# One PSUM accumulation bank moved from the general tiles to the score tiles of a decoder layer

### What does this kernel compute?

```python
x = x + self_attention(layernorm(x), w_qkv, w_proj, b_proj)   # softmax(q k^T / sqrt(8) + log_bias) v, then w_proj
x = x + cross_attention(layernorm(x), ctx, ...)               # q from x; k, v from the normed context (2, 154, 96)
logits = relu(x @ rw1 + rb1) @ rw2 + rb2                      # router, 128 -> 512 -> 8
vals, ids = top_k(logits, 2); probs = softmax(vals)
h = relu(x @ ew1[e] + eb1[e])                                 # each expert e: 128 -> 512 -> 128
x = x + sum over the chosen e of probs[e] * (h @ ew2[e] + eb2[e])
```

### What was edited?

Both counts are constants from which the banks, their semaphores and every wait are made. The plan, the instructions and their order on each engine stay.

```diff
-NB = 3
-NS = 3
+NB = 2
+NS = 4
```

### What does the profiler show before the change?

One profiled execution on the slowest core, in us unless ns is written; L12 is line 12 of the kernel. 1 busy time (PEld: TensorE's weight loads), 2 busy tenths in 40 slices (PEclk: granted clock), 3 DMA queues, 4 the chain that ended last, 5 costly groups with the idle time before them and its releaser, 6 DMA issues.

```text
span 338.0 us, 5232 instructions
## 1 busy us (share of the span) xinstructions
PE 275.3 (81%) x1885; PEld 123.6 (37%) x1885; DVE 215.3 (64%) x437; ACT 209.8 (62%) x388; POOL 85.0 (25%) x58
## 2 busy tenths in 40 slices
PE   6488888887773889996898878778898798799994
PEld 2233222322131111231122456433344555477773
DVE  5576699998867732649895466642134753767673
ACT  1244777666342795764673566467866563989991
POOL 9321575566704051355453000000000000000000
PEclk9575999999997878997899599797999799999999
DMA  6800011112111010111000000000000001000001
GB/s 157 302 17 18 0 38 43 47 35 47 38 41 31 1 49 1 34 47 33 1 0 0 2 0 2 0 1 4 2 0 2 0 2 32 2 3 2 0 2 33
DMA packets 11256, 9.01 MB, mean 27 GB/s; under 512 B 1863, under 2 KB 9945, under 8 KB 11097
## 3 DMA queue, kind: packets, MB, share of 16 engines
q1 hardware_dynamic: 11081, 8.53, 8.8%
q10 hardware_dynamic: 144, 0.07, 0.1%
HBM read 7.03 MB, written 0.52 MB: 22 GB/s over the span
## 4 chain that ended last, share of the span: by engine, by line
PE 45%; ACT 29%; DVE 15%; issue 7%; DMA 1%; POOLq 1%; POOL 1%; ACTq 0%; DVEq 0%
PE obank L1180 7%; ACT prob_s L722 7%; PE obank L1328 6%; ACT prob_s L640 5%; ACT both_s L721 5%; PE sbank L1164 5%; PE bank L1041 4%; PE obank L1210 3%; PE obank L1216 3%; ACT prob_s L721 3%; DVE prob_s L422 2%; PE bank L1304 2%; PE bank L1078 2%; ACT both_s L640 2%; ACT prob_s L654 2%
## 5 line engine op out<-in xcount | busy, mean ns | idle before, releaser
L640 ACT ACTIVATE prob_s<-sbank 128x512 f32<-128x512 f32 x88 | 46.3, 606 | 20.6 <-PE sbank L1164 20.6
L422 DVE TENSOR_TENSOR prob_s<-prob_s,bias_s 128x1024 f32<-128x1024 f32 x33 | 40.9, 1260 | 20.3 <-ACT prob_s L640 20.3
L1015 DVE TENSOR_TENSOR both_s<-prob_s,both_s 128x512 f16<-128x512 f32 x44 | 30.3, 691 | 36.7 <-ACT prob_s L722 36.6
L1164 PE MATMUL sbank<-q_s,kz_s 128*128 128x512 f16 x128 | 41.7, 407 | 13.1 <-ACT both_s L640 5.5
L722 ACT ACTIVATE prob_s<-bank,col_s 128x512 f32<-128x512 f32 x64 | 43.9, 686 | 0.0
L721 ACT ACTIVATE both_s<-bank,col_s 128x512 f16<-128x512 f32 x44 | 30.4, 690 | 21.5 <-PE bank L1306 19.8
L422 POOL TENSOR_TENSOR prob_s<-prob_s,bias_s 128x1024 f32<-128x1024 f32 x11 | 28.0, 2548 | 55.8 <-ACT prob_s L640 55.8
L1328 PE MATMUL obank<-ew2hi_s,both_s 128*128 128x128 f16 x352 | 36.3, 221 | 3.3 <-DVE x_s L1024 2.5
L1180 PE MATMUL obank<-prob_s,v_s 128*32 128x512 f32 x176 | 32.3, 636 | 1.5 <-POOL prob_s L422 1.4
L1328 PEld LDWEIGHTS obank<-ew2hi_s,both_s 128*128 128x128 f16 x352 | 28.8, 99 | 11.4 <-issue 7.8
L1328 PE MATMUL obank<-ew2lo_s,both_s 128*128 128x128 f16 x176 | 32.0, 221 | 0.0
(11 more groups left out here) (167 smaller groups left out, 480.1 us busy)
## 6 DMA issues: line engine op xcount, KB each, us to landing
both_s<-ew SPq DMA_DIRECT2D x16, 256.0 KB, 2.9
bias_s<-c_bias SPq DMA_DIRECT2D x1, 1024.0 KB, 8.7
kz_s<-k_s SPq DMA_DIRECT2D x32, 32.0 KB, 1.9
x_s<-x SPq DMA_DIRECT2D x2, 256.0 KB, 3.9
out<-x_s SPq DMA_DIRECT2D x2, 256.0 KB, 2.3
rw_s<-rw SPq DMA_DIRECT2D x1, 256.0 KB
half_s<-c_half SPq DMA_DIRECT2D x1, 200.0 KB, 4.4
wqkv_s<-w_qkv SPq DMA_DIRECT2D x1, 192.0 KB, 3.1
```

Of the source, the lines that this page charges most:

```text
L422: eng.tensor_tensor(pr, pr, bias_s[:, arg[2]:arg[2] + 1, :].to_broadcast([P, 2, L]), ALU.mult).then_inc(done, 1)
L640: act.activation(prob1_s[slot % NP1][:, j, :], sbank[n % NS][:, :], ACT.Exp, scale=SCALE).then_inc(s_moved[n % NS], 1)
L1015: dve.tensor_tensor(lo[:, m, :], h_s[:, (i * M + m) % 2, :], hi[:, m, :], ALU.subtract).then_inc(h_split, 1)
L1164: pe.matmul(ps[:, :], kz_s[:, (b * G + g) % 2, j, c * P:(c + 1) * P], q16_s[:, b, g, :], start=True, stop=True).then_inc(s_full[n % NS], 1)
```

### How fast was the old version?

| | us |
|---|---|
| median of 3 runs | 335.76 (335.67 to 342.37) |
| span of the profiled execution, first to last instruction | 338.0 |
| TensorE busy in it | 275.3 (81%) |
| VectorE busy | 215.3 (64%) |
| ScalarE busy | 209.8 (62%) |
| GpSimd busy | 85.0 (25%) |

### What did the forecast say?

No engine bounds throughout: self-attention is a loop over TensorE, ScalarE and the bias multiplication, the last expert stretch TensorE itself. 335.8 - 3.5 + 5 + 0.5 = 337.8 us; predicted 337.5, range 331 to 344.

### What happened to the run time?

The kernel now needs 3.3% more time.

The changed kernel takes 346.62 us (median of 4 runs, 345.41 to 348.47) where the kernel before takes 335.72; the ratio is 1.033 (95% interval 1.029 to 1.037), 10.9 us slower. The prediction was 337.5 us, within 331 to 344.

The account below looks back on a forecast made before the run.

Parts of the forecast that it names:

- Four score banks win little, since the wait moves to the bias: Attention stages: of TensorE's 13.9 us exponential waits, about a quarter, 3.5 us, is won; the rest moves to GpSimd's bias.
- The 2.55 us taken as the longest bias multiplication: Self-attention value products: they need the bias of the unit before, which takes up to 2.55 us on GpSimd.
- Nothing is lost in the last 35 us: Last expert stretch: two banks, asked for again after 2.66 us and needing 2.04, keep TensorE's pace; nothing added.
- About 25 hidden tiles in the blended stretch at 0.2 us each, 5 us: 98 us before the last expert stretch: each dispersed hidden tile gets 0.2 us of new wait, 5 us in all.
- The start and the first attention at 0.5 us: Start and spreading of queries and keys in the first stretch: a little is lost, perhaps 0.5 us.
- Slower by over 2%: Whole kernel: outcome given chance 0.16, against 0.77 for within 2% and 0.07 for faster by over 2%.
- half of 13.9 us off 335.8: Faster case, score waits on the path and general banks slack: 322 us in full, 330 if half counts.

### Why was the prediction wrong?

**The main cause.** The change made the kernel 10.9 us slower (335.72 to 346.62 us), and the cause is the third general bank. Taking it away without giving the scores a fourth cost 18.5 us; the fourth score bank gives back 7.7 us of that. Lending the fourth score bank to the general tiles wherever scores rest brought the changed kernel from 346.62 to 330.3 us in two of four runs; the other two, 340.2 and 342.4 us at a lower clock, are also below each of its runs. The lost bank costs twice, as idle time of TensorE and as clock, and the clock is the larger part. With the bank taken away alone, TensorE's idle time grew from 62.7 to 67.5 us and its busy time for the same matmuls from 275.3 to 285.5, at a mean clock of 0.879 instead of 0.914 (profiled executions). In the 98 us ahead of the last expert stretch (the blended stretch), which the change made 6.3 us longer, 2.2 us are idle time and 4.1 us longer matmuls, at 0.90 instead of 0.95. Over the whole kernel the clock varies from run to run: the kernel before spans 333.8 to 333.9 us in its runs at 0.931 to 0.939, and 337.4 to 338.3 us in those at 0.909 to 0.914; the changed kernel got 0.911 at most.

**Four score banks win little, since the wait moves to the bias (3.5 us predicted).** The mechanism holds in self-attention: TensorE's waits for its exponentials fell from 10.9 to 0.6 us, and its wait for GpSimd's bias at the value products rose from 1.4 to 4.5 us. In cross-attention nothing was won: 3.0 us of such waits before, 3.7 after, at another tile. The 2.55 us taken as the longest bias multiplication on GpSimd is the mean; single ones took 2.34 to 2.93. The size was low: with two general banks in both kernels, the fourth score bank is worth about 5 us at nearly the same clock (spans of 351.4 and 352.0 against 346.7 us) and 7.7 us in the medians.

**Nothing is lost in the last 35 us (right).** TensorE is busy for 34.41 of 35.00 us in both traces, and its lag stays at 6.3 us from there to the end. There the prediction's sum from durations held: two banks had 0.6 us to spare in a step of 1.33 us.

**About 25 hidden tiles in the blended stretch at 0.2 us each, 5 us (failed).** The stretch, with 33 hidden tiles by the trace, did become 6.3 us longer, but that 5 lies near 6.3 is luck: only 2.2 us of it are new idle time, the rest is the clock. With two general banks only from the router's first partial sums on, the kernel took 348.4 us, 12.6 us more. The step spread an even wait over all hidden tiles. The longest new waits instead sit at tiles whose reader comes late: the tile of the places, the router's ranks of tokens within each expert, is filled at about 194.9 us and read at 197.7, after the gate arithmetic, and the hidden tile that needs its bank holds TensorE up for 1.11 us, behind another 1.12 us for ScalarE; in exchange a wait of 1.51 us for the gates is gone. A restriction to the two such stretches cost 4.5 us by its ratio (1.013, interval 1.001 to 1.025) and 8.3 us by the median of all its runs, so how much of the 12.6 us they make stays open. At the query spreading, where hidden and query tiles alternate, the changed kernel's lag grows from 2.7 to 6.6 us within 8 us of the trace before, at a mean clock of 0.63 in the stretch about it. That is not shown to come from a missing bank there: the kernel restricted at the two places alone has three general banks at the query spreading and fell back from 2.0 to 6.1 us, at 0.59.

**The start and the first attention at 0.5 us (failed).** With two general banks in this part alone the kernel took 343.52 and 346.19 us in the two runs behind the ratio of 1.025 (1.012 to 1.037), and up to 353.31 in the others; at about the same clock it is 3.4 to 4.3 us over the kernel before. In the trace after, VectorE does two bias multiplications, 2.35 us, before it reads the key tile that TensorE waits for, so the wait at the next key tile is 1.37 us; before, TensorE waits 0.35 us at the matching place. There the work ahead of it in VectorE's order, more than the length of the read (0.74 us), sets how long the bank is held.

**The clock was left out of the sum (failed).** The prediction priced waits as if each cost its own length and had no term for the clock; this is the largest thing that the sum lacked. In the changed kernel's trace two waits of 1.12 and 1.11 us, close together, are followed by a stretch at 1.2 GHz, half the full 2.4: the same hidden matmul takes 0.61 instead of 0.38 us. One wait by itself need not do it: in the kernel before, full clock follows a wait of 1.51 us and one of 1.67. Filling the waits of the expert stretches with 24 useless matmuls raised the mean clock from 0.892 to 0.911 up to 0.915 to 0.938, and the median fell from 346.62 to 342.94 us; one of the four runs, 346.34 us, is no faster than the changed kernel's. The Trainium skill, "TensorE: Matmul & The Clock Gate", section "A second HAM failure mode: psum-queue depth-cycling", tells of a kernel that cycles through PSUM banks and pauses between groups of matmuls often enough that its clock swings between the two levels. This case's runs agree, with the clocks just given.

**The chances.** Slower by over 2% had 0.16. It should have been the likeliest outcome: the losses measured 18.5 us with their clock, the win 7.7. Two slips in the sums do not bear on this: half of 13.9 us off 335.8 gives 328.9 us, not 330, and the forecast of 337.5 us lies 0.3 below its own sum.

### What carries over to other kernels?

Count a rotation's banks by the tile that is held longest in it, from its fill to the end of its read with all that stands ahead of that read in the reader's order; the mean tile does not show it. Where TensorE does the bulk of the work, price a new wait twice, as a wait and as clock: compare the spans of one kernel's own runs at different granted clocks to see what a drop costs. And before moving a bank from one use to another, look whether the two rest at different times, since lending it out can then spare the loss: all four runs of that kernel, 330.3 to 342.4 us, are below the 345.4 to 348.5 of the fixed split with two general banks. Whether it also beats the split of three and three is open, as its two runs at 330.3 us also had the highest clock (0.943), and its other two span what the kernel before spans at such clocks.

The Trainium skill, "Perfetto Trace Analysis", section "Optimization Strategy", says that a gap repeating on the engine that should be saturated can mean there is no room for the next tile. The trace of the kernel before agrees: it shows such gaps at the self-attention scores, 22 of them with 10.9 us in all, and with a fourth bank 0.6 us were left. The runs add that closing them was not worth a bank that another stage uses.

### What did the runs show of the hardware?

The same program, on the same chip, settles at different granted clocks from one execution to the next: the kernel before spans 333.8 us at 0.934 and 338.3 at 0.909. And added matmuls whose result nobody reads can make a kernel faster: with 24 of them, about 0.26 us each where four stand together (1.02 us), the median was 3.7 us lower and the clock higher in all four runs (0.915 to 0.938 against 0.892 to 0.911).
